# NF4 levels from ScalarE signs and one combined VectorE operation each, with the attention's calls in a new order

### Which function is being tuned?

```python
B, T = 2, 1024; H, KV, HD, HID = 32, 8, 128, 512
x = x + attention(layernorm(x), wq, wk, wv, wo)
    # q, k, v = h @ wq, h @ wk, h @ wv; rotary embedding on q and k; 4 query heads share a k/v head
    # softmax(causal(q k^T / sqrt(HD))) v, then @ wo
x = x + ffn(layernorm(x), w1, w2, w3)              # (silu(x @ dq1.T) * (x @ dq2.T)) @ dq3.T, hidden size 1376
x = x + masked_linear(layernorm(x), weight, mask)
x = x + lora_mixture(layernorm(x), A, B, Wr)       # 64 experts, top 16, rank 16

def nf4_quant_dequant(w):                          # for w1, w2 and w3
    flat = w.reshape(-1, 64)
    absmax = jnp.max(jnp.abs(flat), axis=1, keepdims=True)
    normalized = flat / jnp.where(absmax == 0, 1.0, absmax)
    bounds = (NF4_CODE[:-1] + NF4_CODE[1:]) * 0.5
    idx = jnp.searchsorted(bounds, normalized)
    return (NF4_CODE[idx] * absmax).reshape(shape)
```

### Which lines change?

Thirteen of the fifteen levels (all but 0 and 7) no longer compare on VectorE. ScalarE computes Sign(scale * value - offset) into one of two bf16 buffers, +1 above the bound and -1 at or below it, with the two constants chosen for each bound so that no fp32 value gives zero. VectorE then does one scalar_tensor_tensor: sign times the level's code, merged into the running maximum or minimum. For a level on the positive side the value below the bound is then minus the code, which the running maximum (never below 0) drops; the negative side is its mirror. Levels 0 and 7 stay as they were. A Sign waits until the level that read its buffer last is done; a level waits for its Sign. The lists of calls of all five engines are in a new order, as the excerpts show; no matmul, transposition or transfer is added or taken away. The diff is cut: of the reordered lists only the first calls of TensorE, ScalarE and VectorE are shown, while SyncE's, GpSimd's and the rest of all lists are left out.

```diff
 NF4_BLOCKS = 6
-NF4_LINKS = 3 + 15 + 13
+NF4_LINKS = 3 + 15
 NF4_PACE = 342
 assert (NF4_PACE * (NG - 1) // 64) + NF4_BLOCKS == F * D // P // NF4_BLOCK
 NF4_BOUNDS = [float(b) for b in (_CODE32[:-1] + _CODE32[1:]) * np.float32(0.5)]
+
+
+def sign_constants(bound):
+
+    above = float(np.nextafter(np.float32(bound), np.float32(2.0)))
+    for k in range(1, 24):
+        scale = 1.0 + 2.0 ** -k
+        low = np.float32(scale * bound)
+        for c in (low, np.nextafter(low, np.float32(2.0))):
+            if scale * bound < float(c) < scale * above:
+                return scale, float(c)
+    raise ValueError(bound)
+
+
+NF4_SIGNS = [sign_constants(b) for b in NF4_BOUNDS]
 
...
-        nf_val, nf_step = sb("q_val", [P, HB * NF4_BLOCK], F32), sb("q_step", [P, HB * NF4_BLOCK], F32)
+        nf_val, nf_sign = sb("q_val", [P, HB * NF4_BLOCK], F32), sb("q_sign", [P, 2, HB * NF4_BLOCK], BF16)
         nf_pos, nf_neg = sb("q_pos", [P, HB * NF4_BLOCK], F32), sb("q_neg", [P, HB * NF4_BLOCK], F32)
...
         nf_loaded, nf_own, nf_scaled = sem("q_loaded"), sem("q_own"), sem("q_scaled")
+        nf_signed = sem("q_signed")
...
+        def signed(level):
+
+            return level - 1 if level < 7 else level - 2
+
+        def levels_done(n, level):
+
+            return NF4_LINKS * n + 4 + level
...
@@ -734,51 +759,49 @@
                 pe.wait_ge(wo_zeroed, 2)
 
                 def batch(kv, b):
+                    score(kv, b, 1, 0)
                     bank_left(kv, b, 1, 0)
                     project(kv, b, 1, 1)
                     v_left(kv, b, 0)
                     turn_v(kv, b, 1)
-                    score(kv, b, 1, 0)
+                    score(kv, b, 1, 1)
+                    score(kv, b, 1, 2)
                     turn_probs(kv, b, 0, 0)
-                    score(kv, b, 1, 1)
                     bank_left(kv, b, 1, 1)
                     project(kv, b, 1, 2)
-                    score(kv, b, 1, 2)
+                    score(kv, b, 1, 3)
+                    weigh(kv, b, 0, 0)
                     y_left(kv, b, -2)
                     output(kv, b, -1)
-                    weigh(kv, b, 0, 0)
-                    score(kv, b, 1, 3)
+                    turn_probs(kv, b, 1, 0)
+                    score(kv, b, 2, 0)
+                    turn_probs(kv, b, 1, 1)
+                    score(kv, b, 2, 1)
                     bank_left(kv, b, 1, 2)
...
                     nc.scalar.copy(w_hi[:, u, :, :], w_raw[:, :, :]).then_inc(w_hi_done, 1)
+
+                def nf4_sign(kv, b, half, level):
+
+                    n = 2 * (B * kv + b) + half
+                    k = signed(level)
+                    if k == 0:
+                        act.wait_ge(nf_scaled, n + 1)
+                    if k >= 2:
+
+                        act.wait_ge(nf_own, levels_done(n, level - 2 if level not in (8, 9) else level - 3))
+                    scale, offset = NF4_SIGNS[level]
+                    nc.scalar.activation(nf_sign[:, (half + k) % 2, :], nf_val[:, :], ACT.Sign, bias=-offset, scale=scale) \
+                        .then_inc(nf_signed, 1)
 
...
@@ -995,135 +1030,158 @@
                     exponent(0, -1, 8, r)
 
                 def batch(kv, b):
+                    exponent(kv, b, 1, 0)
+                    split_k(kv, b, 1)
                     leave(kv, b, 1, 1)
-                    exponent(kv, b, 1, 0)
+                    exponent(kv, b, 1, 1)
                     split_probs(kv, b, 0, 0)
-                    exponent(kv, b, 1, 1)
-                    split_v(kv, b, 1)
-                    split_k(kv, b, 1)
+                    nf4_sign(kv, b, 0, 1)
+                    nf4_sign(kv, b, 0, 2)
+                    exponent(kv, b, 1, 2)
+                    nf4_sign(kv, b, 0, 3)
                     split_q(kv, b, 1, 1)
                     leave(kv, b, 1, 2)
+                    exponent(kv, b, 1, 3)
+                    nf4_sign(kv, b, 0, 4)
                     if b == 0:
                         split_wo(kv, 0)
-                    exponent(kv, b, 1, 2)
+                    split_v(kv, b, 1)
+                    split_probs(kv, b, 1, 0)
+                    split_probs(kv, b, 1, 1)
                     split_q(kv, b, 1, 2)
-                    exponent(kv, b, 1, 3)
...
 
-                def nf4_before(half_at, level):
-                    return half_at + 3 + 2 * level - (level > 0) - (level > 7)
-
                 def nf4_level(kv, b, half, level):
 
                     n = 2 * (B * kv + b) + half
                     positive = level >= 7
-                    first = level in (0, 7)
                     acc = nf_pos if positive else nf_neg
-                    out = acc if first else nf_step
-                    at = nf4_before(NF4_LINKS * n, level)
                     if level == 0:
                         v.wait_ge(nf_scaled, n + 1)
                         v.wait_ge(nf_ready, n + 1)
-                    v.wait_ge(nf_own, at)
-                    if positive:
-                        nc.vector.tensor_scalar(out[:, :], nf_val[:, :], NF4_BOUNDS[level], NF4_CODE[level + 1],
+                    if level == 0:
+                        nc.vector.tensor_scalar(acc[:, :], nf_val[:, :], NF4_BOUNDS[level], NF4_CODE[level],
+                                                ALU.is_le, ALU.mult).then_inc(nf_own, 1)
+                    elif level == 7:
+                        nc.vector.tensor_scalar(acc[:, :], nf_val[:, :], NF4_BOUNDS[level], NF4_CODE[level + 1],
                                                 ALU.is_gt, ALU.mult).then_inc(nf_own, 1)
                     else:
-                        nc.vector.tensor_scalar(out[:, :], nf_val[:, :], NF4_BOUNDS[level], NF4_CODE[level],
-                                                ALU.is_le, ALU.mult).then_inc(nf_own, 1)
-                    if not first:
-                        v.wait_ge(nf_own, at + 1)
-                        nc.vector.tensor_tensor(acc[:, :], acc[:, :], nf_step[:, :], ALU.max if positive else ALU.min) \
-                            .then_inc(nf_own, 1)
+
+                        v.wait_ge(nf_own, levels_done(n, level - 1))
+                        v.wait_ge(nf_signed, 13 * n + signed(level) + 1)
+                        nc.vector.scalar_tensor_tensor(
+                            out=acc[:, :], in0=nf_sign[:, (half + signed(level)) % 2, :],
+                            scalar=NF4_CODE[level + 1] if positive else -NF4_CODE[level], in1=acc[:, :],
+                            op0=ALU.mult, op1=ALU.max if positive else ALU.min).then_inc(nf_own, 1)
...
@@ -1254,149 +1309,149 @@
 
                 def batch(kv, b):
                     nf4_scale(kv, b, 0)
+                    row_max(kv, b, 1, 0)
                     turn_cos(kv, b, 1, 1)
-                    row_max(kv, b, 1, 0)
+                    row_max(kv, b, 1, 1)
+                    row_max(kv, b, 1, 2)
                     nf4_level(kv, b, 0, 0)
-                    row_max(kv, b, 1, 1)
+                    split_probs(kv, b, 0, 0)
                     nf4_level(kv, b, 0, 1)
-                    split_v(kv, b, 1)
                     turn_cos(kv, b, 1, 2)
                     nf4_level(kv, b, 0, 2)
-                    split_probs(kv, b, 0, 0)
-                    row_max(kv, b, 1, 2)
+                    row_max(kv, b, 1, 3)
                     nf4_level(kv, b, 0, 3)
-                    row_max(kv, b, 1, 3)
+                    scale_output(kv, b, 0)
+                    invert(kv, b, 1)
+                    row_max(kv, b, 2, 0)
+                    row_max(kv, b, 2, 1)
+                    split_probs(kv, b, 1, 0)
...
```

More of the change, by code:

```diff
@@ L448, in batch @@
                     if b == B - 1:
-                        load_w_again(kv, 2)
-                    store_inverse(kv, b, 5)
-                    store_nf4(B * kv + b, 0)
[L452 to L457, removed]
+                        load_w_again(kv, 1)
+                    store_inverse(kv, b, 5)
+                    load_scale_row(kv, b, 5)
+                    load_x(kv, b, 4)
+                    if b == B - 1:
+                        load_w_again(kv, 2)
+                    store_inverse(kv, b, 6)
+                    load_x(kv, b, 5)
+                    if b == B - 1:
+                        load_w_again(kv, 3)
+                    load_x(kv, b, 6)
+                    load_scale_row(kv, b, 6)
+                    store_inverse(kv, b, 7)
+                    store_nf4(B * kv + b, 0)
                     load_nf4_again(kv, b)
                     load_scale_row(kv, b, 7)
+                    store_nf4(B * kv + b, 1)
                     store_inverse(kv, b, 8)
-                    store_nf4(B * kv + b, 1)
-                    if b == B - 1:
-                        load_w_again(kv, 3)
                     load_scale_row(kv, b, 8)
@@ L830, in batch @@
                     weigh(kv, b, 5, 0)
+                    weigh(kv, b, 5, 1)
+                    turn_probs(kv, b, 5, 3)
                     score(kv, b, 6, 2)
```

(124 more changed lines are left out.)

220 lines of the change are left out of this document (97 added, 123 removed).

### What does the profiler show before the change?

One profiled execution on the slowest core, in us unless ns is written; L12 is line 12 of the kernel. 1 busy time (PEld: TensorE's weight loads), 2 busy tenths in 40 slices (PEclk: granted clock), 3 DMA queues, 4 the chain that ended last, 5 costly groups with the idle time before them and its releaser, 6 DMA issues. The chain is left out here.

```text
span 3080.9 us, 51005 instructions
## 1 busy us (share of the span) xinstructions
PE 2817.4 (91%) x16564; PEld 2401.2 (78%) x16564; DVE 2333.7 (76%) x3649; ACT 1356.2 (44%) x2787; POOL 1103.2 (36%) x857
## 2 busy tenths in 40 slices
PE   2799999999999999999999999999997999966799
PEld 2788788888888887888888788888875888855698
DVE  4488988888898889889888888888885544565654
ACT  1455555555455555555555555555552222211311
POOL 0535554453554455454545544453550000000000
PEclk9899999999999999999999999999996999987899
DMA  6212222121222123131212212221220100014000
GB/s 228 72 32 84 67 57 85 46 78 49 84 64 60 57 62 87 34 97 46 78 54 70 85 36 81 63 75 49 74 74 21 31 20 20 20 38 84 11 21 25
DMA packets 120285, 186.58 MB, mean 61 GB/s; under 512 B 26400, under 2 KB 70048, under 8 KB 119904
## 3 DMA queue, kind: packets, MB, share of 16 engines
q1 hardware_dynamic: 120032, 183.35, 20.5%
HBM read 160.89 MB, written 22.42 MB: 60 GB/s over the span
## 5 line engine op out<-in xcount | busy, mean ns | idle before, releaser
L643 PE MATMUL ps<-a_xq,a_w_hi 128*128 128x256 f32 x1568 | 455.5, 290 | 65.3 <-ACT a_swapped L942 22.7
L972 ACT CAST a_pT_hi<-ps 128x512 fp32r<-128x512 f32 x576 | 331.3, 588 | 363.0 <-PE ps L682 185.7
L644 PE MATMUL ps<-a_xq,a_w_hi 128*128 128x256 f32 x1568 | 447.5, 285 | 0.0
L645 PE MATMUL ps<-a_xq,a_w_lo 128*128 128x256 f32 x1568 | 447.4, 285 | 0.0
L1146 DVE TENSOR_REDUCE a_nmax<-ps 128x1 f32<-128x128 f32 (+7 forms) x516 | 383.1, 748 | 77.7 <-PE ps L675 75.2
L496 POOL TENSOR_TENSOR a_swapped<-a_swapped,a_sin 128x512 f32<-128x512 f32 (+1 forms) x196 | 255.4, 1303 | 492.2 <-ACT a_swapped L942 353.4
L1156 DVE TENSOR_TENSOR a_pT_lo<-ps,a_pT_hi 128x512 fp32r<-128x512 f32 x576 | 383.3, 680 | 11.5 <-ACT a_pT_hi L972 10.2
L643 PEld LDWEIGHTS ps<-a_xq,a_w_hi 128*128 128x128 f32 x1568 | 303.8, 194 | 77.2 <-ACT a_swapped L942 26.4
L644 PEld LDWEIGHTS ps<-a_xq,a_w_hi 128*128 128x128 f32 x1568 | 304.1, 194 | 2.5
L645 PEld LDWEIGHTS ps<-a_xq,a_w_lo 128*128 128x128 f32 x1568 | 303.9, 194 | 0.0
L674 PE MATMUL ps<-a_kT_lo,a_qT_hi 128*128 128x512 f32 (+5 forms) x772 | 302.3, 392 | 0.0
(11 more groups left out here) (194 smaller groups left out, 6743.8 us busy)
## 6 DMA issues: line engine op xcount, KB each, us to landing
a_xq<-xT_scratch SPq DMA_DIRECT2D x67, 1024.0 KB, 5.0
a_scale_row<-inv_scratch SPq DMA_DIRECT2D x129, 256.0 KB, 3.9
q_raw<-in_L_ffn_w_dram SPq DMA_DIRECT2D x51, 192.0 KB, 4.6
a_w_raw<-in_L_attn_wq_dram SPq DMA_DIRECT2D x18, 512.0 KB
dq_scratch<-q_deq SPq DMA_DIRECT2D x96, 96.0 KB, 2.9
xT_scratch<-n_xT SPq DMA_DIRECT2D x16, 512.0 KB, 2.6
a_wo_raw<-in_L_attn_wo_dram SPq DMA_DIRECT2D x9, 512.0 KB, 6.2
a_w_raw<-in_L_attn_wo_dram SPq DMA_DIRECT2D x9, 512.0 KB, 4.4
```

The costliest lines, as they stand in the source:

```text
L643: pe.matmul(out, w_hi[:, u, k, cols], x_hi, start=k == 0, stop=False)
L644: pe.matmul(out, w_hi[:, u, k, cols], x_lo, start=False, stop=False)
L645: mm = pe.matmul(out, w_lo[:, u, k, cols], x_hi, start=False, stop=k == KD - 1)
L972: nc.scalar.copy(pT_hi[:, ring_slot(t, j), :], ps[:, ring_bank(t, j), :]).then_inc(ring_hi_done, 1)
```

### What were the times without the change?

| what | value |
|---|---|
| time, median of 3 runs (lowest, highest) | 3079.63 us (3077.28, 3080.47) |
| profiled execution, its own time | 3082.77 us |
| its span in the trace | 3080.9 us |
| TensorE matmuls, busy | 2817.4 us (91%) |
| VectorE, busy | 2333.7 us (76%) |
| ScalarE, busy | 1356.2 us (44%) |
| GpSimd, busy | 1103.2 us (36%) |

### Did it help?

Change in run time: -1.3%.

The changed kernel took 3038.66 us (median of 4 runs, 3034.39 to 3041.19), against 3080.05 us for the kernel before on the same occasion: ratio 0.9867, interval 0.9854 to 0.9881, so 41 us faster. The forecast was 3048 us.

A forecast was written before the change was run, and what follows sets the result against it. TensorE was taken to set the pace, its 96 us of idle time in the attention capping the gain; about a third, 32 us, was taken off 3079.6 us to give 3048 us, range 3008 to 3096 us.

The forecast's parts named there:

- TensorE sets the pace, and VectorE comes next at 87%: In the attention, TensorE is busy 573.96 of 600 us, VectorE 520.32 of 600 (87%), ScalarE 53%.
- TensorE's 96 us of idle time bound the gain, apart from short ramps: Over the 2,210 us attention, relieving VectorE or ScalarE wins at most about 96 us, apart from short ramps behind waits.
- VectorE loses 0.70 us per level, 290 us in all: In 416 levels, VectorE sheds the comparison, about 290 us, if the combined operation costs what the max did.
- a Sign takes about 0.69 us, 285 us in all, and neither engine becomes a limit: On ScalarE, 576-column Signs add 285 us, raising its share to about 66%; neither it nor VectorE limits.
- a third of TensorE's idle time goes, with the reordering, 32 us: In the attention, shorter VectorE blocks and the reordering recover about a third of TensorE's 96 idle us: 32 us.
- the low half of them: TensorE's 20.7 us wait for VectorE to deliver the low half of the probabilities, counted among the waits to shrink.
- The wait for the projection bank: TensorE's 22.7 us wait for ScalarE to empty that bank, itself queued behind VectorE's cosine product; counted on to shrink.
- the strongest way to the other side is that Signs delay exponentials and casts, at 3111 us: In ScalarE's queue, half of 416 Signs delay TensorE 0.15 us each, adding 31 us; chance of slower 0.22.
- DMA stays as it is: Across the kernel, DMA, like GpSimd's work and TensorE's matmuls, was taken as unchanged; no time was booked for it.

### Why the direction was right and the reasons only partly

**The cause of the measured 41 us.** Taking the comparisons off VectorE, with Signs on ScalarE in their place, made most of the gain, and one misplaced load in the new order took more than half of what there was to win. With the old order and the new levels alone the kernel took 3001.8 us, 77 us less than before; with the new order and the old levels alone 3056.9 us, 22 us less; with both, 3038.7 us, 41 us less. The loss sits in one place: the new order puts the load of tile 6's scale row (the inverse row sums with which VectorE scales that tile's output) behind a load of tokens that waits for a projection. With that one call moved ahead of the token loads, the changed kernel took 2978.8 us, 60 us less, and 100 us less than before. So the order is a gain of its own, of about 23 us on top of the new levels, once that call is out of the way.

Over 12 passes the moved call saved 45.1 us: 31.8 us of TensorE's idle time, where its wait for the scaled output had been 33.4 us, and 13.4 us of its busy time. The clock accounts for the latter: TensorE worked at half clock for 34.7 us in 12 passes of the changed kernel and for 6.8 us with the load moved, and half of the difference, an estimate of what it costs, is 13.9 us. No run held the clock apart from the wait, nor the late issue of the load apart from its slow landing (7.3 us in one traced pass, where the median row lands in 4.0 us).

**Step: TensorE sets the pace, and VectorE comes next at 87%.** The shares are read rightly, but they hid what VectorE cost. One of the 16 passes of the kernel before, 137.1 us long, held 118.1 us of VectorE work; relieved of the comparisons alone, in the same order, VectorE worked for 99.4 us and the pass took 132.3 us. In four kernels with a full VectorE, in both orders, its idle time per pass was 18 to 20 us, and 32 to 37 us in those with relieved levels. That fits VectorE as a limit together with TensorE, but is not proof of it, since the four passes lie within 2.9 us. What is shown is that the 13% in which VectorE stood idle were not free room: with less to do in the same order of calls it made the pass 4.8 us shorter.

**Step: TensorE's 96 us of idle time bound the gain, apart from short ramps.** The order of size holds, and what was set aside as ramps was not small. The changed kernel with the moved load won 100 us in all, just above the bound. From the kernel before to it, 12 passes shrank by 75.9 us (1645.3 to 1569.4). Of these, 54.3 us came out of TensorE's idle time (71.7 to 17.4) and 21.7 us out of its busy time (1573.6 to 1552.0). The clock cannot be the reason there, as it never fell in these passes of the kernel before; that the starts behind short waits make up the 21.7 us is not shown.

**Step: VectorE loses 0.70 us per level, 290 us in all.** Somewhat too little: a level went from 1.83 to 0.93 us, 375 us in all by the instructions' durations, and VectorE's busy time fell by 327 us. The combined operation's mean was 0.88 to 1.00 us where the maximum or minimum took 1.10 to 1.17. The medians are alike (750 and 759 ns), so the means differ by how often and how far an operation is stretched by GpSimd's work beside it. That depends on the order: with the new levels in the old order the combined operation's mean was 1.04 to 1.08 us, close to what was forecast.

**Step: a Sign takes about 0.69 us, 285 us in all, and neither engine becomes a limit.** The size is right: 686 ns, 285 us in all by the durations; ScalarE's busy time rose by 229 us. The Trainium skill, "ScalarE: Activation LUTs", section "What ACT_TABLE_LOAD costs", gives 186 ns + 0.833 ns per element for an activation with immediate scale and bias, an estimate of 666 ns for 576 elements; the trace agrees within 20 ns. ScalarE's table loads number 16 in both kernels, so a Sign among exponentials brought none. That ScalarE's share leaves the time alone did not hold quite: with 219 us of further Signs, in the old order with the new levels, the kernel took 24 to 28 us longer. At that rate, an estimate, the change's own 285 us of Signs cost 31 to 36 us; no run measured them.

**Step: a third of TensorE's idle time goes, with the reordering, 32 us.** This is the step that failed, in two ways that nearly cancelled, so that it was luck that 3048 us came so close to 3039. The third was a guess, and too small: the levels alone won 77 us, and with the reordering, its late load moved, 100 us. And the reordering, booked as a help only, brought a new wait that no term held: the scale row, which cost 60 us. The waits that went were those for the probabilities: 35.8 us in 12 passes before, 7.2 us with the levels alone. The forecast took 20.7 us for the low half of them, where a second row of the same trace has 15.3 us more for the same half. The wait for the projection bank, on which the forecast also counted, stayed at 12 us in 12 passes with the levels alone and fell to 4.7 us in the changed kernel, so the order brought that part.

**Step: the strongest way to the other side is that Signs delay exponentials and casts, at 3111 us.** More work on ScalarE does cost time, as the added Signs showed, but the relief of VectorE outweighed it by far: the levels alone took the time 77 us down, with all their Signs in it. What took gain back was SyncE's list, of which the forecast said only that DMA stays as it is. The transfers stayed; their place among waits did not.

**What is not settled.** That the new levels win 77 us is shown; by which property of VectorE's work they do so is not. With VectorE filled again by a reduction of 0.74 us ahead of each merged level, the kernel took 3034.4 us, so only 29 to 33 of the 77 us came back, although 15.4 of the 18.7 us of work per pass had. VectorE then worked 3.2 us less per pass than before and the pass was 2.9 us shorter than before, which fits a VectorE limit. But TensorE's waits for probabilities stayed low with the filler, 9.6 us in 12 passes against 35.8 before. So their length may matter more than their sum: a level held VectorE for over 3 us 56 times before and 8 times with the filler. GpSimd's work also fell, from 67.4 to 65.0 us per pass. No run parts these.

### What carries over to other kernels?

Move work off an engine that is full near 90% even where another one is the busiest: its idle share is not free room when it works in order and another engine waits for its results. Look at the longest stretches in which it is held as well as at their sum. When a gain is to be explained, run each half of the change alone, and set each time against the kernel before on the same occasion. When calls are reordered, read the queue of the DMA issues too: a load that waits for an engine's progress holds back every small load behind it. Here that cost 13 to 16 us with the old levels and about 60 us with the new ones. After a change that wins, look for a wait that occurs once per pass; here moving one call was worth more than the whole change.

### What did the runs show of the hardware?

Some of VectorE's operations on SBUF data stretch when GpSimd works at the same time, and others do not. The durations in ns (least/median/most) of the kernel before:

```profile
L1236 DVE TENSOR_SCALAR q_step<-q_val x192: 439/451/2614, 115.5 to 2274.2; 128x576 f32<-128x576 f32 x192
...
L1240 DVE TENSOR_TENSOR q_pos<-q_pos,q_step x224: 757/759/1805, 157.6 to 2297.4; 128x576 f32<-128x576 f32 x112
```

The reduction over the same 576 values, in the kernel with VectorE filled again:

```profile
L1298 DVE TENSOR_REDUCE q_most<-q_val x416: 715/744/774, 114.7 to 2248.7; 128x9 f32<-128x576 f32 x139
```

One case in the kernel before, GpSimd beside VectorE in order of time:

```profile
456.78 1.30 POOL L512 TENSOR_TENSOR a_qT_lo<-a_turned,a_qT_hi 128x512 fp32r<-128x512 f32 x1 [0.73 <-ACT a_qT_hi L952]
456.95 1.45 DVE L1233 TENSOR_SCALAR q_step<-q_val 128x576 f32<-128x576 f32 x1
...
458.32 1.29 POOL L496 TENSOR_TENSOR a_swapped<-a_swapped,a_sin 128x512 f32<-128x512 f32 x1 [0.24 <-ACT a_swapped L942]
458.43 1.79 DVE L1240 TENSOR_TENSOR q_pos<-q_pos,q_step 128x576 f32<-128x576 f32 x1
```

The comparison, 0.45 us when alone, ends 0.32 us after GpSimd's operation does, and the merge, 0.76 us when alone, takes 1.79 us. The rest of that trace says the same. The 176 comparisons without GpSimd beside them took at most 0.46 us, and the 240 others 0.90 us in the mean; the 168 merges without it took at most 0.76 us, and the 248 others 1.38 us in the mean. Of the reductions, 256 ran beside GpSimd. The Trainium skill, "SBUF — State Buffer", section "SBUF: two separate sides", says that VectorE and GpSimd share one pair of ports as an exclusive lock, which a VectorE operation takes when it runs in a two-port mode, or when it has two SBUF inputs and GpSimd's operation reads SBUF. The trace agrees as far as the inputs go: the merge with two SBUF inputs was held up, while the reduction with one input never took over 774 ns, and the scaling of the output, with one input in PSUM and one in SBUF, never over 1108 ns in the kernel before. The comparison has one SBUF input and was held up all the same; by the same section of the Trainium skill it must then have run in a two-port mode, which no run here shows. So a comparison moved to ScalarE also takes away an operation that could be held up. The second surprise was the clock. During a TensorE wait of 4.4 us the granted clock fell to 0.50 and stayed there for 6.8 us, 4.6 us of them after the wait, and right behind a wait of 1.8 us that ended at 494.8 us it stood at 0.50 for 3.4 us. Waits of 1.8 us that ended at 765.4 and 1032.4 us were followed by no such drop.
